# Feed-forward tiles in the transpose banks, the end of each step in another order, LN1's shift on GpSimd

**Profiler page.** How to read it: one execution, slowest core, us unless ns; L and a number is a source line. 1 busy time by engine, 2 the same in 40 slices (tenths; PEclk the granted TensorE clock), 3 DMA queues, 4 the chain that set the end, 5 groups by cost and what they waited for, 6 DMA issues and landing times.

```text
span 683.5 us, 12610 instructions
## 1 busy us (share of the span) xinstructions
PE 589.9 (86%) x4459; PEld 315.2 (46%) x4488; DVE 505.1 (74%) x1083; ACT 399.9 (59%) x617; POOL 428.9 (63%) x346
## 2 busy tenths in 40 slices
PE   5474849999999989899999989999999999999494
PEld 2132335554546454555545454545455554545251
DVE  4742787787878768787878778878888786858464
ACT  3555526566585837475766748474756566372631
POOL 8753343958667674939486765849393957364563
PEclk9777979999999999999999999999999999999898
DMA  8578836566867575786946684767857684435004
GB/s 297 179 164 172 232 107 136 124 211 146 229 129 237 108 218 123 164 205 138 254 109 212 142 237 93 210 144 184 193 134 223 145 191 103 151 83 165 16 16 153
DMA packets 170732, 110.66 MB, mean 162 GB/s; under 512 B 135856, under 2 KB 161968, under 8 KB 164656
## 3 DMA queue, kind: packets, MB, share of 16 engines
q1 hardware_dynamic: 170672, 109.88, 63.0%
HBM read 39.07 MB, written 16.78 MB: 82 GB/s over the span
## 4 chain that ended last, share of the span: by engine, by line
POOL 23%; DVE 22%; PE 21%; issue 19%; ACT 9%; SPq 4%; POOLq 0%; DMA 0%; DVEq 0%; ACTq 0%
PE ps_proj L362 14%; POOL pT_lo L1115 7%; POOL res L1126 4%; DVE res L883 4%; POOL yq L1111 3%; DVE res L847 3%; ACT pT_hi L654 3%; POOL xn_hilo L1104 3%; DVE nmax L841 2%; PE ps_score L394 2%; POOL res L1122 2%; DVE attT_lo L899 2%; POOL rstd L1095 2%; PE ps_tr L447 2%; DVE q_max L863 2%
## 5 line engine op out<-in xcount | busy, mean ns | idle before, releaser
L362 PE MATMUL ps_proj<-xnT,wq_hi 128*128 128x512 f16 x512 | 156.4, 388 | 11.6 <-DMA xnT<-xn_hilo 11.6
L1115 POOL TENSOR_TENSOR pT_lo<-p,pT_hi 128x1024 f16<-128x1024 f32 x48 | 101.5, 2129 | 38.7 <-ACT pT_hi L654 38.6
L616 ACT ACTIVATE attT_hi<-ps_tr 128x512 f16<-128x512 f32 x64 | 38.0, 597 | 145.5 <-PE ps_tr L447 145.5
L1104 POOL TENSOR_TENSOR xn_hilo<-xn,xn_hilo 128x512 f16<-128x512 f32 x64 | 74.5, 1174 | 54.0 <-ACT xn_hilo L616 54.0
L362 PE MATMUL ps_proj<-wo_hi,attT_hi 128*128 128x512 f16 x256 | 97.2, 380 | 4.8 <-DVE attT_lo L899 4.7
L362 PE MATMUL ps_proj<-xnT,wq_lo 128*128 128x512 f16 x256 | 99.0, 387 | 0.0
L1100 POOL TENSOR_TENSOR rstd<-ve,half 128x2 f32<-128x2 f32 x32 | 22.4, 701 | 121.3 <-DVE ve L858 121.3
L362 PE MATMUL ps_proj<-wo_hi,attT_lo 128*128 128x512 f16 x256 | 97.0, 379 | 0.0
L362 PE MATMUL ps_proj<-wo_lo,attT_hi 128*128 128x512 f16 x256 | 97.0, 379 | 0.0
L841 DVE TENSOR_REDUCE nmax<-ps_score 128x16 bf16<-128x1024 f32 x64 | 77.7, 1216 | 13.8 <-PE ps_score L394 13.8
L1126 POOL TENSOR_TENSOR res<-res,bias_b 128x512 f32<-128x512 f32 x64 | 79.4, 1273 | 11.1 <-DVE pT_lo L824 11.1
(11 more groups left out here) (94 smaller groups left out, 1247.9 us busy)
## 6 DMA issues: line engine op xcount, KB each, us to landing
x_in<-in_x SPq DMA_DIRECT2D x16, 1024.0 KB, 6.9
res<-in_x SPq DMA_DIRECT2D x16, 1024.0 KB, 5.7
out_x<-res SPq DMA_DIRECT2D x15, 1024.0 KB, 4.8
q_hilo<-qT_hi SPq DMA_DIRECT2D x64, 128.0 KB, 2.4
q_hilo<-qT_lo SPq DMA_DIRECT2D x64, 128.0 KB, 2.4
q_max<-qT_hi SPq DMA_DIRECT2D x64, 128.0 KB, 2.4
y<-in_L_xattn_Wq SPq DMA_DIRECT2D x1, 1024.0 KB, 11.2
pT_hi<-in_L_ffn_ternary_weight SPq DMA_DIRECT2D x1, 1024.0 KB, 16.8
```

The lines of the kernel that those rows point to most:

```text
L362: last = pe.matmul(dst, lhsT, rhs, start=k0 and n == 0, stop=k1 and n == len(pairs) - 1)
L1104: gp.tensor_tensor(xn_hilo[:, t, 1, :], xn[:, t % 2, :], xn_hilo[:, t, 0, :], ALU.subtract).then_inc(xn_split, 1)
L1115: gp.tensor_tensor(pT_lo[:, 2 * c:2 * c + 2, :].rearrange("p a n -> p (a n)"), p32[:, c % 2, :], pT_hi[:, 2 * c:2 * c + 2, :].rearrange("p ...
```

**Timings so far.**

| | before |
|---|---|
| median of 3 runs | 686.86 us (686.12 to 686.9) |
| the profiled execution's own time | 685.64 us |
| its span | 683.5 us |
| TensorE (PE) busy | 589.9 us, 86% |
| VectorE (DVE) busy | 505.1 us, 74% |
| GpSimd (POOL) busy | 428.9 us, 63% |
| ScalarE (ACT) busy | 399.9 us, 59% |
| granted TensorE clock, 115 to 635 us | 1.00 |

**Task.**

```python
x = x + tanh(g_xattn) * cross_attention(layernorm(x), ctx, ctx)      # 16 heads of 32, 64 keys
y = layernorm(x)
y_int = clip(round(y / act_scale), -127, 127)
x = x + tanh(g_ffn) * ((y_int * act_scale) @ (ternary - 1).T + bias)
```

**Change tried.** Feed-forward tiles 0 and 1 of a group write the two ps_tr banks in place of the ps_proj banks, and with that wait for the rounding that reads ps_tr instead of the last query tiles; tiles 2 and 3 stay in ps_proj. The output projection of tiles 0 and 1 then waits for the feed-forward adds of tiles 2 and 3, and the transposes of tiles 0 and 1 for the adds of tiles 0 and 1. The end of a step has a new order on TensorE and VectorE. The product of mean and reciprocal deviation of the first LayerNorm goes from four VectorE operations to one of GpSimd, with one small negation on VectorE.

```diff
         ve1 = sb("ve1", [P, T], F32)
+        nmean1 = sb("nmean1", [P, T], F32)
         rstd1 = sb("rstd1", [P, 2, T], F32)
...
         block = ctx.enter_context(nc.Block())
+
+        def ffn_bank(g, t):
+            return (ps_tr if has(g + 2) and t < 2 else ps_proj)[:, t % 2, :]
         def run_steps(engine, step):
...
                         pe.wait_ge(y_rounded, T * s)
+                        if has(s + 1):
+                            pe.wait_ge(out_ready, T * (s - 1) + t + 1)
                 pe.wait_ge(att_ready, T * s + t + 1)
...
             def project_out(g, s, t):
...
                     pe.wait_ge(x1_ready, T * g + t - 1)
-
+                elif has(g - 1) and has(g + 1):
+                    pe.wait_ge(out_ready, T * (g - 1) + t + 3)
                 pe.wait_ge(attT_ready, T * g + t + 1)
...
             def feed_forward(g, s, t):
-                if t >= 2:
+                if has(s + 1):
+                    if t < 2:
+                        pe.wait_ge(y_rounded, T * (g + 1))
+                    else:
+                        pe.wait_ge(qT_ready, C * (s + 1) + t + 1)
+                elif t >= 2:
                     pe.wait_ge(out_ready, T * g + t - 1)
-                elif has(s + 1):
-                    pe.wait_ge(qT_ready, C * (s + 1) + t + 3)
                 else:
...
                 for k in range(C):
-                    last = pe.matmul(ps_proj[:, t % 2, :], yqT[:, t, k, :], wt_T[:, k, :],
+                    last = pe.matmul(ffn_bank(g, t), yqT[:, t, k, :], wt_T[:, k, :],
                                      start=k == 0, stop=k == C - 1)
...
                 project_q(s + 1, s, 1 - slot, C - 1)
-                for t in range(T):
-                    if has(s - 1):
-                        feed_forward(s - 1, s, t)
-                    if has(s):
-                        apply_v(s, b, bank, t)
-                    if has(s) and t >= 2:
-                        transpose_att(s, t - 2)
+                feed_forward(s - 1, s, 0)
+                feed_forward(s - 1, s, 1)
+                apply_v(s, b, bank, 0)
+                apply_v(s, b, bank, 1)
+                transpose_att(s, 0)
+                apply_v(s, b, bank, 2)
+                transpose_att(s, 1)
+                feed_forward(s - 1, s, 2)
+                apply_v(s, b, bank, 3)
+                feed_forward(s - 1, s, 3)
...
             def normalise(g, slot, t):
                 if t == 0:
-                    act.wait_ge(ln1_done, T * (g + 1))
+                    act.wait_ge(ln1_done, g + 1)
                 n = T * g + t - 1
...
                 dve.wait_ge(mv1_done, T * (g + 1))
+                V.tensor_scalar(nmean1[:, :], mv1[:, :, 0], -1.0, None, ALU.mult).then_inc(ve1_done, 1)
                 V.tensor_scalar(ve1[:, :], mv1[:, :, 1], EPS, None, ALU.add).then_inc(ve1_done, 1)
...
             def stats1(b1, slot, t):
...
                                 ALU.subtract).then_inc(p_last_ready, 1)
-
-            def shift1(g, slot):
-                dve.wait_ge(rstd1_done, g + 1)
-                for t in range(T):
-                    V.tensor_scalar(nb1[:, slot, t:t + 1], mv1[:, t, 0:1], rstd1[:, slot, t:t + 1], -1.0,
-                                    ALU.mult, ALU.mult).then_inc(ln1_done, 1)
             def low_qT(g, c):
...
             def add_ffn(g, slot, t):
...
                 dve.wait_ge(ffn_done, T * g + t + 1)
-                V.scalar_tensor_tensor(out=res[:, slot, t, :], in0=ps_proj[:, t % 2, :], scalar=consts[:, 3:4],
+                V.scalar_tensor_tensor(out=res[:, slot, t, :], in0=ffn_bank(g, t), scalar=consts[:, 3:4],
                                        in1=res[:, slot, t, :], op0=ALU.mult, op1=ALU.add).then_inc(out_ready, 1)
...
             def divide(s, t):
...
                 low_qT(s + 1, 3)
-                for t in range(T):
-                    add_ffn(s - 1, 1 - slot, t)
-                    if t == 1 and has(s + 3):
-                        shift1(s + 3, 1 - slot)
-                    divide(s, t)
-                    if t >= 2:
-                        low_attT(s, t - 2)
+                add_ffn(s - 1, 1 - slot, 0)
+                add_ffn(s - 1, 1 - slot, 1)
+                divide(s, 0)
+                divide(s, 1)
+                low_attT(s, 0)
+                divide(s, 2)
+                low_attT(s, 1)
+                add_ffn(s - 1, 1 - slot, 2)
+                divide(s, 3)
+                add_ffn(s - 1, 1 - slot, 3)
             def shifted_kv(n):
...
             def rsqrt1(g, slot):
-                pool.wait_ge(ve1_done, g + 1)
+                pool.wait_ge(ve1_done, 2 * (g + 1))
                 gp.tensor_tensor(rstd1[:, slot, :], ve1[:, :], half[:, :], ALU.pow).then_inc(rstd1_done, 1)
+                pool.wait_ge(rstd1_done, g + 1)
+                gp.tensor_tensor(nb1[:, slot, :], nmean1[:, :], rstd1[:, slot, :], ALU.mult).then_inc(ln1_done, 1)
             def rsqrt2(g, n):
```

More of the change, by code:

```diff
@@ L978, in _ @@
             low_weight(wv_lo, wv32, wv_hi).then_inc(wv_ready, 1)
-            shift1(0, 0)
             shifted_kv(3)
@@ L993, in _ @@
             shifted_kv(7)
-            shift1(1, 1)
             dve.wait_ge(small_loaded, 16 * 6)
@@ L1003, in _ @@
                 low_qT(0, c)
-            shift1(2, 0)
             row_max(0, 0)
@@ L1031, in _ @@
                 divide(0, t)
-                if t == 1:
-                    shift1(3, 1)
                 if t >= 2:
```

**Forecast.** The loop's 14 steps were taken to set the time, through the chain from GpSimd's bias adds via VectorE to TensorE's output projection. 686.9 + 14 x 1.12 = 702.6 us; predicted 702.5 us, range 694 to 708, slower at 0.86.

**Effect.** Run time went up by 2.2%.

| | before | after |
|---|---|---|
| median of 4 runs | 686.49 us | 701.31 us (700.77 to 701.59) |
| ratio, 95% interval | | 1.0216 (1.0198 to 1.0234) |
| the profiled execution's own time | 685.64 us | 700.77 us |
| its span | 683.5 us | 698.7 us |
| VectorE busy | 505.1 us | 500.4 us |

The change makes the kernel 14.8 us slower.

A forecast was written before the change was run, and what follows sets the result against it.

The forecast's parts named there:

- VectorE waits about 0.5 us for the second bias add, and the first tile comes 1.2 us later: End of each loop step: second feed-forward add, now ahead of the first divide, waits until 356.7; first attention tile at about 358.4.
- The projection starts 1.12 us later in each step: End of each loop step: first output projection at about 362.55 instead of 361.43, carried by TensorE into the next step.
- TensorE and VectorE reach the projection together, so the reused bank costs nothing by itself: Before the output projection: VectorE's third add ends at 362.5; TensorE arrives at the same moment after work that took 4.1 us before.
- TensorE's wait for qT_lo brings nothing when it goes: End of each step: the last 0.8 us wait goes, but only becomes later TensorE idle time; first bias add ends at 355.5 regardless.
- GpSimd's new product fits in its wait: On GpSimd, ahead of the bias adds: the added product fits in the existing 0.6 us wait, so their release stays the same.
- The shift is worth 0.48 us in each step at most, 6.7 us: VectorE's four shifts leave each step's chain; rival: slack absorbs the delay, saving 14 x 0.48, giving 680.2 us; faster: 0.10.
- A longer idle time could lower the clock: On TensorE in the loop: longer idling could lower its granted clock from 1.00 and add to the forecast; no size given.

**Why the prediction was right, and where its sum hid errors.**

The main cause of the slowdown is the order on VectorE. The second feed-forward add stands ahead of the first divide, so the divide waits for GpSimd's second bias add, and TensorE waits 2.5 us in each step for the first attention tile. With the first divide alone put ahead of that add, the changed kernel fell from 701.3 to 683.6 us; with the whole order of before put back, and everything else of the change kept, it took 673.3 us. The order costs 28 us, some 6 of them by the lowered clock, and the shift's move gives 14.2 us back (672.0 us with it alone, against 686.2).

Point by point:

- *VectorE waits about 0.5 us for the second bias add, and the first tile comes 1.2 us later.* Right. The wait is 0.47 us. The first divide ends 4.18 us behind the start of the bias adds (358.48 to 362.66), and the prediction had 4.16.
- *The projection starts 1.12 us later in each step.* Nearly right: 1.28 us in the mean. The shortfall is in two small terms: the transpose starts 4.33 us behind the start of the bias adds instead of 4.16, and TensorE's last six tiles take 4.18 us instead of 4.1. Over 14 steps the term is 17.9 us instead of 15.7.
- *TensorE and VectorE reach the projection together, so the reused bank costs nothing by itself.* Right. The third feed-forward add ends at 366.93 and the projection starts at 366.99, right behind TensorE's own matmuls. With the first divide put first the add ends at 358.76, 0.29 us ahead of the projection, so the bank isn't waited for there. The banks and their waits with the old order gave 673.3 us, against 672.0 without them, and the intervals of the two ratios overlap.
- *TensorE's wait for qT_lo brings nothing when it goes.* Right: even with the old order put back the wait only moved, to 1.05 us a step ahead of PV (11.5 us in 11 times).
- *GpSimd's new product fits in its wait.* Right. From the start of the reciprocal deviation to the first bias add it takes 1.64 us after (356.84 to 358.48) and 1.65 us before.
- *The shift is worth 0.48 us in each step at most, 6.7 us.* Wrong; this is the term that was mis-sized. The move alone saves 14.2 us, 13.2 in the two profiled executions: about 0.5 us in each step (36.74 to 36.2, in all 6.0 us), 5.7 us at the loop's returns, and 1.5 us ahead of the first projection. On top of the new order it saves even more, 18.4 us (719.7 with the shift back on VectorE, 701.3 without), partly because the clock there falls in 8 steps instead of 3. The rows on the stand-still, 8.6 us in 2 times, were there in the trace of before; the prediction took all 14 steps for alike.
- *A longer idle time could lower the clock.* Named but not put into the sum. By the lengths of the steps it cost 5.8 us. The whole kernel gained 4.3 us when the idle time was filled with useless matmuls (697.0 us against 701.3); 1.2 us of the difference stand ahead of the first projection and 0.9 in the step behind the last long one, where that run was the slower.

So 702.5 us came close to 701.3 us because two terms that were left out, about +6 us of clock and -9 us at the returns and ahead of the loop, nearly cancel, and a third of +2 us, from the 1.28 us in place of 1.12, closes most of the gap. The direction was safe; the closeness was partly luck.

What stays open is a part of the order's cost. With the first divide put first, a step still takes 37.07 us, 0.8 more than with the whole old order (36.27), and TensorE still waits 1.3 us for the first divide. There the first transpose starts 3.10 us behind the start of the bias adds, and 4.47 us of TensorE's work follow without a gap of over 0.2 us. That this work, which the new order stacks behind the wait, is the rest is an argument from the timeline; no run isolates it. Nor does a run change the order on TensorE or on VectorE alone. How much comes from the shift ahead of the loop is only roughly known: the first projection starts at 100.93 and 102.09 us in the two kernels with the shift on VectorE, and between 97.65 and 99.47 us in the six with it on GpSimd, one execution each.

**What to carry to other kernels.**

Where engines hand tiles to one another, put the operation that feeds the busiest engine first, and not behind one whose own input comes later: here one line in the wrong place cost 17.7 us of 701. Taking away a wait at the head of a stage is worth nothing as long as the next thing on the chain comes at the same time, as TensorE's wait for qT_lo did here. Before summing over steps, take the length of every step from the trace: the odd ones (loop returns, steps at a lower clock) hold terms as large as the one under study.

**What the runs showed of the hardware.**

- With a wait of TensorE of 2.5 us in every step the clock fell to half in 3 of the loop's 12 steps, one in four, and not in the others; with waits of 3.0 us it was 8 steps, with 1.3 us and 0.4 us none. What picks the steps isn't shown. A fallen clock cost 1.56 us of a step. The granted clock in the middle of such a step is 0.50, that is 1.2 GHz, and 1.00 in ordinary steps. The Trainium skill, "TensorE: Matmul & The Clock Gate", Part 1, says that the clock gate has two levels, 1.2 and 2.4 GHz; the trace agrees, and the values between them in the rows are means over a window.
- VectorE stood still for 4.2 to 4.9 us at the return of a loop in the two kernels with the longer loop body and the old order, whose q14 has 24 packets, and not in the kernels whose body is three instructions a step shorter (14 or 15 packets); four added memsets of a single column brought it back. The Trainium skill, "Runtime: NRT & Kernel Launch", section "Instruction fetch mechanics", says that a taken branch to a target outside the small window of instructions already fetched makes the engine wait for a fetch. The trace agrees in kind; no row here counts the instructions of the loop body against that window. With the new order and the shift on VectorE the packets were 24 and VectorE's first add behind the return came only 0.5 to 0.9 us late, which this reading alone doesn't explain.
